# Expert tiles of a mixture-of-experts layer: rings of four, and two engines' code as loops

**Profile.** How to read it: one execution, slowest core, us unless ns; L and a number is a source line. 1 busy time by engine, 2 the same in 40 slices (tenths; PEclk the granted TensorE clock), 3 DMA queues, 4 the chain that set the end, 5 groups by cost and what they waited for, 6 DMA issues and landing times.

```text
span 318.8 us, 6452 instructions
## 1 busy us (share of the span) xinstructions
PE 264.7 (83%) x1941; PEld 131.3 (41%) x1941; DVE 177.3 (56%) x431; ACT 230.1 (72%) x366; POOL 81.0 (25%) x137
## 2 busy tenths in 40 slices
PE   2589989959989898989898989997788997899930
PEld 2455644211222222222222222226467987799930
DVE  4799974324454545454545454547794734767723
ACT  4458776958999999999999999971695414455510
POOL 8892014001010101010101010403037836443430
PEclk9999999998999999999999999999999799999995
DMA  7999693910000101010101010184001136011014
GB/s 206 358 401 404 217 207 91 141 29 21 20 21 20 23 19 24 17 27 14 27 14 28 13 30 11 33 329 206 3 18 50 35 101 169 25 35 34 27 40 190
DMA packets 29012, 29.31 MB, mean 92 GB/s; under 512 B 15342, under 2 KB 22914, under 8 KB 28865
## 3 DMA queue, kind: packets, MB, share of 16 engines
q1 hardware_dynamic: 27536, 26.21, 26.9%
q0 software_dynamic: 1456, 2.86, 3.0%
HBM read 21.62 MB, written 7.45 MB: 91 GB/s over the span
## 4 chain that ended last, share of the span: by engine, by line
PE 42%; issue 16%; ACT 15%; DVE 12%; DMA 6%; SPq 3%; DVEq 2%; another core or an unknown queue 1%; ACTq 1%; POOL 1%; POOLq 0%
PE bank L1389 12%; ACT w2T L1078 9%; PE bank L1371 6%; PE bank L1502 5%; PE bank L1239 3%; PE bank L1520 3%; PE bank L1510 3%; ACT arenaB L1078 3%; DMA kparts_dram<-arenaC 2%; PE bank L1201 2%; DVE arenaB L954 2%; SPq L330 1%; PE bank L1265 1%; DMA arenaA<-ys_dram 1%
## 5 line engine op out<-in xcount | busy, mean ns | idle before, releaser
L764 DVE TENSOR_TENSOR arenaA<-bank,arenaA 128x512 f32<-128x512 f32 x80 | 55.2, 691 | 80.3 <-PE bank L1389 80.3
L1078 ACT ACTIVATE arenaB<-bank 128x1024 f32<-128x1024 f32 x80 | 77.5, 1021 | 7.0 <-PE bank L1371 4.8
L1078 ACT ACTIVATE w2T<-bank 128x1024 f32<-128x1024 f32 x80 | 76.6, 1030 | 3.0 <-PE bank L1371 2.4
L1371 PE MATMUL bank<-qS,keys 64*128 64x512 bf16 x328 | 63.1, 389 | 14.1 <-ACT w2T L1078 7.2
L1371 PEld LDWEIGHTS bank<-qS,keys 64*128 64x128 bf16 x328 | 15.7, 92 | 102.4 <-ACT w2T L1078 49.7
L1111 ACT ACTIVATE mask_u<-bank,arenaB 128x128 f32<-128x128 f32 x92 | 26.0, 370 | 35.5 <-PE bank L1502 28.6
L1389 PE MATMUL bank<-arenaB,vcur 128*32 128x512 f32 x320 | 42.8, 607 | 2.4 <-DVE vcur L757 2.2
L418 POOL CAST keep<-flags 128x1 f32 x12 | 2.2, 187 | 162.6 <-DVE arenaC L656 142.9
L1389 PE MATMUL bank<-w2T,vcur 128*32 128x512 f32 x320 | 43.5, 616 | 0.0
L1502 PE MATMUL bank<-arenaB 128*128 128x128 f32 x184 | 25.6, 283 | 6.0 <-issue 3.4
L1502 PEld LDWEIGHTS bank<-arenaB 128*128 128x128 f32 x184 | 22.2, 191 | 8.6 <-DVE arenaB L946 4.7
(11 more groups left out here) (320 smaller groups left out, 343.8 us busy)
## 6 DMA issues: line engine op xcount, KB each, us to landing
mask_u<-in_L_ffn_w_dram SPq DMA_DIRECT2D x2, 2048.0 KB, 10.2
mask_u<-in_mask_BxSxS_bk_dram SPq DMA_DIRECT2D x6, 560.5 KB, 12.4
ctx_sb<-in_ctx_dram SPq DMA_DIRECT2D x3, 768.0 KB, 12.9
qS<-qparts_dram SPq DMA_DIRECT2D x4, 448.0 KB
mask_u<-in_mask_BxSxS_bk_dram SPq DMA_DIRECT2D x6, 240.0 KB, 10.7
keys_in<-kparts_dram SPq DMA_DIRECT2D x40, 32.0 KB
mask_u<-in_mask_BxSxS_bk_dram SPq DMA_DIRECT2D x1, 1121.0 KB, 8.2
qparts_dram<-arenaA SPq DMA_DIRECT2D x2, 512.0 KB, 8.3
```

Source lines behind the costliest of these rows:

```text
L764: nc.vector.tensor_tensor(a, bank[:, 4 + k % 2, :], a, ALU.add).then_inc(s["ac"], 1)
L1078: nc.scalar.activation(probs[u % 8], bank[:, 2 * (u % 2):2 * (u % 2) + 2, :].rearrange("p a b -> p (a b)"), ACT.Exp, scale=SCALE).then_inc ...
L1371: last = mm(bank[:, 2 * (u % 2) + a, :], keys[rows, g, :], qS[rows, g, cols], start=not hides, stop=True, tile_position=(64 * a, 0))
```

**Timings so far.**

| what | value |
|---|---|
| time, median of 3 runs | 319.02 us (318.85 to 319.07) |
| the profiled execution's span | 318.8 us |
| PE (TensorE matmul) busy | 264.7 us, 83% |
| ACT (ScalarE) busy | 230.1 us, 72% |
| DVE (VectorE) busy | 177.3 us, 56% |
| POOL (GpSimd) busy | 81.0 us, 25% |
| expert tiles, 273 to 299 us: PE, DVE, ACT busy | 24.89, 18.16, 13.69 us of 26.00 |
| granted clock of PE from 256 to 308 us | 1.00 of full speed |

**Reference program.**

```python
x = x + xattn(layernorm(x), ctx, ctx, mask, ...)
# experts, on x = layernorm(x)
probs = softmax(einsum('bsd,ed->bse', x, gate_w))
topk_probs, topk_idx = top_k(probs, 2)
oh = one_hot(topk_idx, 8)
h = gelu(einsum('bsd,fed,bske->bskf', x, w1, oh) + b1[topk_idx])
y = einsum('bskf,def,bske->bskd', h, w2, oh) + b2[topk_idx]
out = sum(y * topk_probs[..., None], axis=-2)
```

**Patch.** The rings of staging buffers and of output buffers get four buffers instead of three; `wst` moves to the memory of `mask_u8`. ScalarE runs tiles 2 to 21 as a loop of five rounds, VectorE tiles 8 to 19 as a loop of three rounds, four tiles a round. Inside the loops the tile's number is a register value plus a constant, and so are the values that the semaphore waits compare with, the address from which the expert's number is loaded, and the address of the gate column. TensorE's and GpSimd's code stays straight. The padding slots get eight spare regions instead of seven.

```diff
+RING = 4
+SPARE = [[j] for j in range(FIRST)] + [list(range(FIRST + b, NT, RING)) for b in range(RING)]
+LOOPED = FIRST + RING
+ROUNDS = (NT - LOOPED - 2) // RING
...
+        wst = masks_f32[:, 4096:4096 + RING * WST].rearrange("p (b c) -> p b c", b=RING)
...
-            def slot_rows(j):
-                dve.wait_ge(s["T_ps"], j + 1)
+            def slot_rows(r, j):
+                dve.wait_ge(s["T_ps"], r * RING + j + 1)
                 if j >= 2:
-                    dve.wait_ge(s["hps"], j - 1)
+                    dve.wait_ge(s["hps"], r * RING + j - 1)
                 nc.vector.tensor_copy(xsT[:, j % 2, :], bank[:, j % 2, 0:P]).then_inc(s["T_sb"], 1)
...
-            def stage(j):
-                e = dve.value_load(tile_e_i[0:1, j:j + 1], min_val=0, max_val=E - 1)
-                if j >= 3:
-                    dve.wait_ge(s["yps"], j - 2)
-                nc.vector.tensor_copy(wst[:, j % 3, 0:512], w1T[:, bass.ds(e, 1), :, :].rearrange("p x a f -> p (x a f)"))
+            def stage(r, j):
+                e = dve.value_load(tile_e_i[0:1, bass.ds(r * RING + j, 1)], min_val=0, max_val=E - 1)
+                if j >= RING:
+                    dve.wait_ge(s["yps"], r * RING + j - 3)
+                nc.vector.tensor_copy(wst[:, j % RING, 0:512], w1T[:, bass.ds(e, 1), :, :].rearrange("p x a f -> p (x a f)"))
...
-            def gated(j):
-                dve.wait_ge(s["yps"], j + 1)
-                if j >= FIRST + 3:
-                    dve.wait_ge(y_out[j % 3], 16 * ((j - FIRST) // 3))
-                nc.vector.tensor_scalar(ysb[:, j % 3, :], bank[:, 4 + j % 2, 0:P], xs_sb[:, j, D:D + 1], None, ALU.mult).then_inc(s["yacc"], 1)
+            def gated(r, j):
+                dve.wait_ge(s["yps"], r * RING + j + 1)
+                if j >= LOOPED:
+                    dve.wait_ge(y_out[j % RING], 16 * r + 16 * ((j - FIRST) // RING))
+                nc.vector.tensor_scalar(ysb[:, j % RING, :], bank[:, 4 + j % 2, 0:P], xs_sb[:, bass.ds(r * RING + j, 1), D:D + 1].rearrange("p a b -> p (a b)"),
+                                        None, ALU.mult).then_inc(s["yacc"], 1)
...
-            for j in range(FIRST, NT):
+            for j in range(FIRST, LOOPED):
+                stage(0, j + 2)
+                slot_rows(0, j + 2)
+                gated(0, j)
+            with dve.Fori(0, ROUNDS) as r:
+                for j in range(LOOPED, LOOPED + RING):
+                    stage(r, j + 2)
+                    slot_rows(r, j + 2)
+                    gated(r, j)
+            for j in range(LOOPED + ROUNDS * RING, NT):
                 if j + 2 < NT:
-                    stage(j + 2)
-                    slot_rows(j + 2)
-                gated(j)
+                    stage(0, j + 2)
+                    slot_rows(0, j + 2)
+                gated(0, j)
...
+            def gelus(r, j):
+                act.wait_ge(s["hps"], r * RING + j + 1)
                 if j >= 2:
-                    act.wait_ge(s["yps"], j - 1)
+                    act.wait_ge(s["yps"], r * RING + j - 1)
                 for a in range(FT):
                     last = nc.scalar.activation(hT[:, j % 2, a, :], bank[:, 2 + j % 2, a * P:(a + 1) * P],
-                                                ACT.Gelu_apprx_tanh, bias=wst[:, j % 3, 1024 + a:1025 + a])
+                                                ACT.Gelu_apprx_tanh, bias=wst[:, j % RING, 1024 + a:1025 + a])
                 last.then_inc(s["hact"], 1)
+            for j in range(2):
+                gelus(0, j)
+            with act.Fori(0, (NT - 2) // RING) as r:
+                for j in range(2, 2 + RING):
+                    gelus(r, j)
+            for j in range(2 + (NT - 2) // RING * RING, NT):
+                gelus(0, j)
```

More of the change, by code:

```diff
@@ L39 @@
 TURNS = [(0, 4, 0), (4, 6, 1), (6, 8, 6)]
-SPARE = [[j] for j in range(FIRST)] + [list(range(FIRST + b, NT, 3)) for b in range(3)]
+RING = 4
+SPARE = [[j] for j in range(FIRST)] + [list(range(FIRST + b, NT, RING)) for b in range(RING)]
 XS_CUTS = [(FIRST, 6), (0, FIRST), (6, 12), (12, 18), (18, NT)]
 WST = 1032
+LOOPED = FIRST + RING
+ROUNDS = (NT - LOOPED - 2) // RING
 COMBOS = [(0, 0), (1, 0), (2, 0), (0, 1), (1, 1), (0, 2), (1, 2)]
@@ L196, in build @@
         below = tail[:, 192:256].rearrange("p (e f) -> p e f", f=E)
-        wst = tail[:, 256:256 + 3 * WST].rearrange("p (b c) -> p b c", b=3)
-        xsT = tail[:, 3352:3608].rearrange("p (b q) -> p b q", b=2)
-        ysb = tail[:, 3608:3992].rearrange("p (b d) -> p b d", b=3)
+        wst = masks_f32[:, 4096:4096 + RING * WST].rearrange("p (b c) -> p b c", b=RING)
+        xsT = tail[:, 256:512].rearrange("p (b q) -> p b q", b=2)
+        ysb = tail[:, 512:512 + RING * P].rearrange("p (b d) -> p b d", b=RING)
         offset = arenaA[:, 3264:3264 + FIRST]
@@ L207, in build @@
         ramp = after[:, 6400:6528]
-        fill = w1T[:, :, :, :].rearrange("p e a d -> p (e a d)")[:, 1536:1536 + len(SPARE) * ROW].rearrange("p (b c) -> p b c", b=len(SPARE))
+        fill = w1T[:, :, :, :].rearrange("p e a d -> p (e a d)")[:, 1512:1512 + len(SPARE) * ROW].rearrange("p (b c) -> p b c", b=len(SPARE))
         tile_idx = after[0:1, 1024:1216].rearrange("p (j e) -> p j e", e=E)
@@ L236, in build @@
                  "gt gtexp gxr gmid rdy gT_ps gT_sb hps hact yps yacc b2ps outs vinit sp_at pool_at dve_at pe_at hs "
-                 "qn_ps kn_ps bd bd_ps bd_sqrt bd_row kones sqr cc_ps cc_sb kk_ps wk_sb own y_gated xs_fill fill rows scat T_ps T_sb stg rank_ps slot tile_tab acc0 acc1 fin tconst s2 bias k_first kb_sb qk_rows qk_ps qk_sb m_qc qsqr rowkey pick k0_ps "
+                 "qn_ps kn_ps bd bd_ps bd_sqrt bd_row kones sqr cc_ps cc_sb kk_ps wk_sb own y_gated xs_fill fill scat T_ps T_sb stg rank_ps slot tile_tab acc0 acc1 fin tconst s2 bias k_first kb_sb qk_rows qk_ps qk_sb m_qc qsqr rowkey pick k0_ps "
                  "kc m_kc").split()
@@ L242, in build @@
         xs_in = [sem(f"xs_in{k}") for k in range(len(XS_CUTS))]
-        y_out = [sem(f"y_out{k}") for k in range(3)]
+        y_out = [sem(f"y_out{k}") for k in range(RING)]
         block = es.enter_context(nc.Block())
@@ L329, in _ @@
             for b, tiles in enumerate(SPARE):
-                sp.dma_start(xs_dram.rearrange("(j s) c -> s j c", s=P)[:, tiles[0]:tiles[-1] + 1:3, :],
+                sp.dma_start(xs_dram.rearrange("(j s) c -> s j c", s=P)[:, tiles[0]:tiles[-1] + 1:RING, :],
                              fill[:, b:b + 1, :].broadcast_to([P, len(tiles), ROW])).then_inc(s["xs_fill"], 16)
@@ L343, in _ @@
             sp.wait_ge(s["scat"], 16 * 2 * QT + 16 * FIRST)
-            for b in range(3):
-                sp.wait_ge(y_out[b], 16 * len([j for j in range(FIRST, NT) if j % 3 == b]))
+            for b in range(RING):
+                sp.wait_ge(y_out[b], 16 * len([j for j in range(FIRST, NT) if j % RING == b]))
             sp.dma_start(back[0].rearrange("p (t d) -> p t d", d=D), ys_dram[0:S, :].rearrange("(p t) d -> p t d", t=QT)).then_inc(s["acc0"], 16)
@@ L488, in _ @@
             for k in range(2):
-                nc.gpsimd.iota(rows[k][:, :, ROW - 1].bitcast(I32), [[1, QT]], base=k * S, channel_multiplier=QT).then_inc(s["rows"], 1)
-            pool.wait_ge(s["rows"], 2)
+                nc.gpsimd.iota(rows[k][:, :, ROW - 1].bitcast(I32), [[1, QT]], base=k * S, channel_multiplier=QT).then_inc(s["tconst"], 1)
+            pool.wait_ge(s["tconst"], 11)
             pool.wait_ge(s["xs_fill"], 16 * len(SPARE))
@@ L506, in _ @@
                 nc.gpsimd.indirect_dma_start(ys_dram, bass.IndirectOffsetOnAxis(ap=xs_sb[:, j, ROW - 1:ROW].bitcast(U32), axis=0),
-                                             ysb[:, j % 3, :], None).then_inc(y_out[j % 3], 16)
+                                             ysb[:, j % RING, :], None).then_inc(y_out[j % RING], 16)
         def layer_norm(dve, xin, xout, scratch, done, sqrt_done):
@@ L940, in _ @@
             dve.wait_ge(s["wtb_sb"], 16)
-            def slot_rows(j):
-                dve.wait_ge(s["T_ps"], j + 1)
+            def slot_rows(r, j):
+                dve.wait_ge(s["T_ps"], r * RING + j + 1)
                 if j >= 2:
-                    dve.wait_ge(s["hps"], j - 1)
+                    dve.wait_ge(s["hps"], r * RING + j - 1)
                 nc.vector.tensor_copy(xsT[:, j % 2, :], bank[:, j % 2, 0:P]).then_inc(s["T_sb"], 1)
-            def stage(j):
-                e = dve.value_load(tile_e_i[0:1, j:j + 1], min_val=0, max_val=E - 1)
-                if j >= 3:
-                    dve.wait_ge(s["yps"], j - 2)
-                nc.vector.tensor_copy(wst[:, j % 3, 0:512], w1T[:, bass.ds(e, 1), :, :].rearrange("p x a f -> p (x a f)"))
-                nc.vector.tensor_copy(wst[:, j % 3, 1024:1024 + FT], b1T[:, bass.ds(e, 1), :].rearrange("p x a -> p (x a)"))
-                nc.vector.tensor_copy(wst[:, j % 3, 512:1024], w2T[:, bass.ds(e, 1), :, :].rearrange("p x a d -> p (x a d)")).then_inc(s["stg"], 1)
@@ L956, in gated @@
-            def gated(j):
```

(36 more changed lines are left out.)

**Effect.** New time over old: 1.0098, so slower.

The changed kernel took 323.19 us, median of 7 runs (321.22 to 325.39), beside 319.07 us for the kernel before (318.45 to 323.85, 7 runs). The ratio is 1.0098, 95% interval 1.0065 to 1.0132: 3.1 us slower. Timed a second time beside the kernel before, it took 322.09 us against 318.85 us, ratio 1.0092 (1.0062 to 1.0123). The raw median of the first comparison lies 0.4 us above the predicted range; the ratio times 319.02 us gives 322.1 us, which lies in it. Ratios leave out executions that took over 1.5% more than the fastest of the same kernel.

The account below looks back on a forecast made before the run. A chain alternating between VectorE and TensorE, 4.26 us per two expert tiles, was taken as the bound. Register work 0.6 to 1.2 plus jumps 0.5 less gain 0.5 made about 0.8 us slower: 319.8 us, range 317.6 to 322.8.

Parts of the forecast that it names:

- register work of 0.6 to 1.2 us: Expert tiles, VectorE's queue: two or three more instructions behind the expert number's load, 0.1 to 0.2 us in six turns.
- jumps of 0.5 us: Three jumps back of VectorE's loop over the expert tiles, perhaps 0.5 us in all.
- a gain of 0.5 us: VectorE's queue at 291.19: about 0.5 us of a 0.91 us gap, perhaps for new instructions, would go.
- idle time of 0.23 us of ScalarE: Attention tiles' loop: ScalarE idle 0.23 us about once a round, taken as guide to the price of a jump.
- The place of the register work: VectorE's 0.41 us gap behind the load of the expert's number: added arithmetic there lengthens a turn by 0.1 to 0.2 us.
- the strongest way to the other side: VectorE's stalls come from fetching straight-line code; shorter code removes them, giving 317.6 us; faster by over 0.2%: chance 0.30.
- the stall of 1.21 us at tile 5: VectorE's stall without visible cause in the fifth or sixth expert tile, 1.21 us; stays because that code isn't looped.
- the ring of four brings nothing by itself: Expert tiles: no gain expected, since buffers of the ring of three come back ahead of use in the steady part.
- ScalarE's loop is off the chain: Expert tiles: ScalarE's loop adds nothing to the chain, since ScalarE waits over 0.7 us ahead of each tile.

**Why the prediction was right, and where it was not.**

**Main cause.** VectorE's loop over the expert tiles costs 1.6 us, more than half of the 2.9 to 3.1 us measured. The rest, 1.3 to 1.5 us, is not settled. With rings of four and all else equal, straight code took 37.67 us from the gated copy of tile 4 to that of tile 22, and looped code 39.28 us. The stretch was the same within 0.1 us in all traces of a kind: 39.25 to 39.32 us in six traces of kernels whose VectorE loops, 37.65 to 37.75 us in four with straight code; the first trace of the kernel before, 39.88 us, has a stall of its own, told of below. With ScalarE's code straight again and VectorE's looped, the kernel took 316.74 us against 316.52 us with both loops (both with the filling of the padding moved away).

**About 0.8 us slower in all, from register work of 0.6 to 1.2 us and jumps of 0.5 us less a gain of 0.5 us: right in direction, too small in all.** The kernel lost 2.9 to 3.1 us, near the upper end of what was thought possible. The loops' cost alone, forecast at 1.1 to 1.7 us, was 1.61 us. The turn of two tiles grew from 4.26 to 4.39 us, which is 0.13 us, and the prediction had 0.1 to 0.2 us. Split by the starts of the gated copies in the changed and in the straight kernel: entering the loop (tiles 4 to 8) 0.29 us, the three rounds (8 to 20) 0.91 us, the exit (20 to 22) 0.41 us, together 1.61 us. Six turns of 0.13 us are 0.78 us of it; entry, jumps and exit are the other 0.83 us, not 0.5 us. That 0.5 us was taken from an idle time of 0.23 us of ScalarE in the attention loop, but that idle time ended with a product of TensorE, so it was never shown to be the price of a jump.

**The place of the register work was wrong.** It was put behind the load of the expert's number, for six waits and two addresses a tile (VectorE's loop has five waits that compare with a register). That gap did grow, from 0.40 to 0.50 us, but the copies behind it took it up: VectorE's leg stayed 2.06 us. What lengthened the chain stands ahead of the gated copy: the wait for the down product now belongs to a register instruction of 0.075 us with some 0.05 us behind it, and only then the copy starts. TensorE's leg with that wait grew from 2.20 to 2.33 us. So the agreement of 0.13 us with the forecast 0.1 to 0.2 us is luck: the register work that was counted was hidden, and other register work of like length was not. Here a value that no longer is a constant cost most where it stands between a wait and the work that was waiting.

**The gain set against it did not exist.** The prediction took off 0.5 us for a 0.91 us gap in VectorE's queue that looping would remove. In the one trace of the kernel before the turn with that gap took 4.67 us instead of 4.26 us, so it did cost 0.41 us there. In the straight kernel with rings of four the like gap was 0.77 us and cost 0.14 us (2.07 us instead of 1.93 us between two gated copies), and the three other traces of straight code have the same 2.06 or 2.07 us, and the loop has gaps of 0.87 to 0.90 us at its jumps. Shorter code, the strongest way to the other side, brought no time that the measurements show.

**That the stall of 1.21 us at tile 5 stays: wrong.** It stayed nowhere. From tile 4 to tile 5 the one trace of the kernel before has 4.41 us; each of the ten other traces has 2.06 to 2.15 us, and three of those are of kernels with the same expert code as the kernel before. It belonged to one execution. For this reason the two first traces, laid side by side, show the looped tiles 0.6 us faster than the straight ones, and they are 1.6 us slower.

**That the ring of four brings nothing by itself in the expert tiles, and that ScalarE's loop is off the chain: right.** In straight code a kernel with rings of three and one with rings of four both took 37.67 us over that stretch, and writing ScalarE's loop out changed it by 0.04 us.

**What it left out.** The sum stopped at the expert tiles. A ring of four also makes eight filling transfers out of seven, and these stand in SyncE's queue at 52 us, ahead of the attention's key rows. In the first two traces the key parts left at 58.87 us instead of 57.15 us, ScalarE waited 5.51 us instead of 3.82 us, and TensorE, idle for longer (5.33 us instead of 3.86 us), was granted 0.50 of its clock from 72 to 78 us instead of 0.78. That this place costs time is shown: with all filling behind the attention loop the kernel before fell to 314.67 us from 318.85 us, and the changed one to 316.52 us. The number of transfers counts at equal bytes: five instead of eight in the changed kernel gave 2.1 us back, 23 instead of seven in the kernel before cost 4.1 us.

**What stays open.** What is left of the measured 2.9 to 3.1 us after the loops' 1.6 us, 1.3 to 1.5 us, fits this queue but was not isolated. The traces, one of each kernel but the changed one, point to it: outside the stretch from tile 4 to tile 22, the two traces of the changed kernel have 282.2 and 280.8 us, that of its straight form 281.6 us, and that of the kernel before 278.9 us, so that the loops show no cost elsewhere, while kernels with eight transfers took longer there than the one with seven. The times speak less clearly: the eighth transfer alone, in straight code, cost 0.1 us (-0.7 to +0.8) with rings of three (four executions of 323.7 to 324.0 us out of 11 left out) and 0.4 us (-0.5 to +1.3) with rings of four, while issuing it late in the changed kernel gave 2.4 us back, though the key parts left only 0.12 us earlier. The intervals of the changed kernel begin at 2.0 us, so that 1.6 plus 0.4 us would just do; whether loops and filling make each other worse can't be told from these runs.

The Trainium skill (DMA: Bandwidth & Descriptors, section Queues, rings and completion order) states that on each DMA engine the descriptors of a queue are consumed in ring order. The traces are in line with it: behind the filling the key parts took 6.62 us from issue to landing, and with the filling moved away the key rows, which wait for that landing, were issued 2.14 us after them (54.27 and 56.41 us).

**What to carry to other kernels.**

Before straight code becomes a loop, look on the engine that bounds the stage for each wait whose value turns into a register: here the register work between the wait and the waiting instruction cost 0.13 us a turn of two tiles, 0.8 us over six turns, and entry, jumps and exit about as much again. A loop on an engine with slack (ScalarE here, over 0.6 us of waiting ahead of each tile looked at) cost nothing that was seen. A ring's length also sets how much setup is issued elsewhere: follow it to its queue, and keep setup that is needed late out of the way of small urgent transfers; moving seven such transfers was worth 4 us, more than anything in the change itself.

**What the runs showed that was not expected.**

- One trace can carry a stall of 2.3 us (tile 4 to 5: 4.41 us against 2.06 to 2.15 us elsewhere) that another execution of the same code doesn't have. A stretch is compared over several traces before it is believed.
- The time to issue the filling transfers is not steady: eight took 6.17 us, eight others 4.68 us with 1.53 us for the next one, and 23 single tiles 12.07 us, 0.52 us each.
- Of 8 us by which the key parts left later, only 4.3 us reached ScalarE's wait (8.08 us against 3.82 us) and 4.1 us the time.
- With the filling away from the key rows the looped kernel took 316.01 to 317.19 us in 4 executions, against 320.25 to 323.41 us in 9 with it; that it scatters less is not shown, as the kernel before with its filling moved took 314.40 to 318.59 us in 6.
